# A decoder block: where weights are rounded and decoded, and who copies two transposed tiles

**Trace summary.** The page is one execution under the profiler, slowest core; times in us unless marked ns, Lnnn a source line. Parts: engine busy times, 40 slices in busy tenths (PEclk is TensorE's granted clock), DMA queues, the critical chain, the costliest instruction groups (busy, mean ns, idle before and its releaser), DMA issues.

```text
span 1206.3 us, 13337 instructions
## 1 busy us (share of the span) xinstructions
PE 943.4 (78%) x4476; PEld 450.4 (37%) x4476; DVE 809.5 (67%) x1487; ACT 595.0 (49%) x995; POOL 312.9 (26%) x288
## 2 busy tenths in 40 slices
PE   5912565513235899989989998998999899999997
PEld 1311232201112444434444443444444345444443
DVE  5498987648898678587667858766785864843111
ACT  1457898634544654555465455546445434442220
POOL 2006664102202133123213312321331232121120
PEclk9955867756656999999999999999999999999999
DMA  9773653161201011200110020012001001000000
GB/s 334 291 145 126 214 183 107 52 227 52 70 18 35 18 36 46 80 13 4 41 65 1 18 79 10 1 38 67 1 18 45 10 1 53 18 1 27 9 1 35
DMA packets 48275, 78.07 MB, mean 65 GB/s; under 512 B 13845, under 2 KB 14997, under 8 KB 48208
## 3 DMA queue, kind: packets, MB, share of 16 engines
q1 hardware_dynamic: 40400, 64.59, 16.2%
q0 software_dynamic: 7808, 12.64, 3.7%
HBM read 72.96 MB, written 14.71 MB: 73 GB/s over the span
## 4 chain that ended last, share of the span: by engine, by line
PE 28%; DVE 23%; ACT 15%; issue 11%; POOL 1%; DMA 1%; DVEq 0%; ACTq 0%; SPq 0%; POOLq 0%
PE psum L1622 5%; PE psum L1620 5%; PE psum L1621 5%; DVE hidden L1225 4%; PE psum L1604 3%; PE psum L1605 3%; PE psum L1607 3%; PE psum L1640 2%; ACT L1449 2%; DVE sum_v L1184 2%; ACT silu L1449 2%; ACT inverse L1432 2%; DVE kt L1192 2%; DVE shared_u L1242 2%; ACT L1432 1%
## 5 line engine op out<-in xcount | busy, mean ns | idle before, releaser
L1604 PE MATMUL psum<-xh,w_gu_h 128*128 128x512 f16 x704 | 272.0, 386 | 44.7 <-DVE hidden L1225 35.4
L1605 PE MATMUL psum<-xlo,w_gu_h 128*128 128x512 f16 x704 | 273.1, 388 | 0.0
L1124 POOL TENSOR_TENSOR hidden_l<-hidden,hidden_h 128x512 f16<-128x512 f32 x88 | 112.8, 1281 | 396.0 <-ACT hidden_h L1453 396.0
L1607 PE MATMUL psum<-xh,w_gu_l 128*128 128x512 f16 x704 | 185.5, 387 | 0.0
L1225 DVE SCALAR_TENSOR_TENSOR hidden<-psum,kd,silu 128x512 f32<-128x512 f32 x88 | 65.5, 744 | 156.4 <-ACT silu L1449 156.4
L1453 ACT ACTIVATE hidden_h<-hidden 128x512 f16<-128x512 f32 x88 | 55.5, 630 | 199.2 <-DVE hidden L1225 199.2
L1620 PE MATMUL psum<-w_d,hidden_h 128*128 128x512 f16 x352 | 133.4, 379 | 0.0
L1621 PE MATMUL psum<-w_d,hidden_h 128*128 128x512 bf16 x352 | 133.4, 379 | 0.0
L1622 PE MATMUL psum<-w_d,hidden_l 128*128 128x512 f16 x352 | 133.4, 379 | 0.0
L1604 PEld LDWEIGHTS psum<-xh,w_gu_h 128*128 128x128 f16 x704 | 69.8, 99 | 136.3 <-DVE hidden L1225 46.4
L1607 PEld LDWEIGHTS psum<-xh,w_gu_l 128*128 128x128 bf16 x704 | 70.5, 100 | 87.8 <-issue 8.5
(11 more groups left out here) (303 smaller groups left out, 1677.6 us busy)
## 6 DMA issues: line engine op xcount, KB each, us to landing
arena<-in_x SPq DMA_DIRECT2D x8, 1024.0 KB, 9.4
x_ring<-in_x SPq DMA_DIRECT2D x8, 1024.0 KB, 6.0
vT<-in_ctx SPq DMA_DIRECT2D x32, 256.0 KB, 3.1
out<-hidden SPq DMA_DIRECT2D x32, 256.0 KB, 2.0
slot_rows<-arena SPq DMA_DIRECT2D x8, 768.0 KB, 3.6
arena<-in_xT SPq DMA_DIRECT2D x4, 1024.0 KB, 10.2
w_d<-in_Wd SPq DMA_DIRECT2D x6, 512.0 KB, 13.7
w_d<-in_Wg SPq DMA_DIRECT2D x2, 1024.0 KB, 8.6
```

Of the source, the lines that this page charges most:

```text
L1124: pool.tensor_tensor(hl[:, j, :], h[:, j % 2, :], hh[:, j, :], ALU.subtract).then_inc(hl_ready, 1)
L1604: pe.matmul(bank(2 * b + n), p.w_gu_h[:, k, a], xh[:, k, :], start=(k == 0), stop=False)
L1605: pe.matmul(bank(2 * b + n), p.w_gu_h[:, k, a], xlo[:, k, :], start=False, stop=False)
L1607: mm = pe.matmul(bank(2 * b + n), p.w_gu_l[:, k, a], xh[:, k, :], start=False, stop=(k == KH - 1))
```

**Timings so far.**

| | before |
|---|---|
| median of three executions | 1210.69 us (1209.84 to 1211.33) |
| profiled execution: its own time | 1208.03 us |
| profiled execution: its span | 1206.3 us |
| busy: TensorE, VectorE, ScalarE, GpSimd | 943.4, 809.5, 595.0, 312.9 us |
| last logits of group 7 by TensorE; expert masks ready | 58.9; 70.7 us |
| last work of VectorE in the first block; the second block begins | 234.3; 245.5 us |
| first feed-forward product | 385.0 us |
| VectorE and ScalarE busy, 120 to 200 us | 70.2 and 70.6 of 80 us |
| TensorE busy, 500 to 1100 us | 566.9 of 600 us |
| splitting the down scales (L162 to L164) | 0.89 + 0.83 + 1.49 us |
| one `down` step (L168 to L193) | 0.43 + 0.50 + 0.69 + 0.69 + 0.69 us |
| one weight set: rounding by VectorE, signs by ScalarE | 2.2; 3.0 us |

**Task.**

```python
x = x + mixture(ln(x))       # 8 routed experts, top 2, capacity 384 rows each, and one shared expert
x = x + wkv(ln(x), ctx)      # per channel and sequence: a decaying running sum, (e1*aa + e2*v) / (e1*bb + e2)
x = x + ffn(ln(x))           # rms-normalised result

def _mlp(x, wg, wd, ng, nd):                 # each expert, shared one too: 512 -> 2*256 -> 512
    g, u = split(_bitlinear(x, wg, ng))
    return _bitlinear(silu(g) * u, wd, nd)   # x: rms norm, rounded to 8 bits by its row's maximum
                                             # w: rounded to -1, 0, 1 by the mean of abs(w)
def ffn(x):                                  # 512 -> 2*1408 -> 512, weights of 4 bits, scales per 128 inputs
    gate, up = split(x @ (fp4(gate_up_packed) * scales))
    y = (silu(gate) * up) @ (fp4(down_packed) * scales)
    return y / sqrt(mean(y * y) + 1e-6)
```

**Change tried.** The parts of the first block that work on x have two equal chunks in place of three quarters and one quarter; only groups 1 and 3 are turned on the chip, the other six load x transposed (two more loads of 1 MB). VectorE does the statistics of groups 4 to 7 behind the first chunk's choice. Three weight sets are rounded and signed ahead of the first expert (the first and the other two around `shift_logits`, the third set's signs behind `probabilities`), and sets 3 and 4 inside the loop. The gathers of one expert share one semaphore. The words and scales of the down weights and the first x of the second block have places of their own (`middle`, `late`) and are loaded by the end of the first block; VectorE splits the scales and does steps 0 and 1 of `down` at that block's end, and the other steps one iteration earlier. The copies `shared_qT` and `shared_q2T` from PSUM go from VectorE to ScalarE. The buffers `xg`, `gain_up`, `hidden_h`, `hidden_l`, `scale_low` and `scale_high` move into `middle` and `late`.

```diff
         unit = self.p.units[:, m, :]
-        dve.wait_ge(self.total, m + 1)
+        dve.wait_ge(self.total, m + 1 if m >= self.FRONT else 3 if m < 3 else self.FRONT)
         dve.tensor_scalar(unit, total, 1e-5, None, ALU.max).then_inc(self.united, 1)
...
+    CHUNKS = ((0, NT // 2), (NT // 2, NT))
+    TURNED = (1, 3)
     UNDERFLOW = 87.3
...
+        xg = p.middle[:, 0:held].rearrange("p (r j h) -> p r j h", r=RING, h=H)
         cols = [a[:, 0:NT * S].bitcast(BF16).rearrange("p (n c s) -> p n c s", n=NT, c=2)
...
+        gain_up = p.middle[:, held:held + 2 * H].rearrange("p (a h) -> p a h", a=2)
         gain_down = sb("ex_gain_down", [P, 2, F], F32)
...
-        turned_by = lambda g: max(g, 0) // 2 * KH
+        turned_by = lambda g: KH * sum(1 for a in TURNED if a < g)
+        loads_to = lambda g: sum(1 for a in range(g % XS, g + 1, XS) if a not in TURNED)
         x_turns = [p.psum[:, b, :] for b in (4, 5)]
...
                     sp.dma_start(x_ring[:, s, :, :], x_view[:, g * G:(g + 1) * G, :]).then_inc(x_in[s], 16)
-                    if g % 2:
+                    if g in TURNED:
                         return
                     wait(sp, logits_done, g - XS + 1)
-                    sp.dma_start(xT_ring[:, s, :, :], xT_view[:, :, g * N:(g + 1) * N]).then_inc(xT_in[s // 2], 16)
+                    sp.dma_start(xT_ring[:, s, :, :], xT_view[:, :, g * N:(g + 1) * N]).then_inc(xT_in[s], 16)
 
...
                             sets.sp_load(sp, m)
+                    if r == E - 2:
+                        sp.wait_ge(qT_psum, E * ST)
+                        sp.dma_start(dec_d.low, t["d_scale_rows"]).then_inc(w_in, 16)
+                        sp.dma_start(dec_d.words, t["d_words"]).then_inc(w_in, 16)
+                    if r == E - 1:
+                        sp.wait_ge(p.decoded, dec.GATE_UP_STEPS)
+                        sp.dma_start(p.late[:, 0:G * H].rearrange("p (j h) -> p j h", h=H), x_view[:, 0:G, :]).then_inc(p.x_first, 16)
...
                             out=nr[:, r, j, :], out_offset=None, in_=p.norm_rows,
                             in_offset=bass.IndirectOffsetOnAxis(ap=at, axis=0),
-                            bounds_check=z.TOK - 1, oob_is_err=False).then_inc(gathered[r][j], 16)
+                            bounds_check=z.TOK - 1, oob_is_err=False).then_inc(gathered[r], 16)
 
                 def power(e):
...
                 statistics(3)
-                statistics(4)
-                statistics(5)
                 dve.wait_ge(const, N_CONST)
                 squares_of(0)
                 choose(0)
-                statistics(6)
                 factors_of_norms(0)
-                statistics(7)
+                for g in range(R // 2, R):
+                    statistics(g)
                 squares_of(1)
+                factors_of_norms(1)
                 choose(1)
-                factors_of_norms(1)
 
                 flat = lambda a: a.rearrange("p e t -> p (e t)")
...
                 dve.tensor_copy(p.token_of[:, :], idf[:, 1, :]).then_inc(token_ready, 1)
-                for m in range(sets.FRONT):
-                    sets.dve_round(dve, m, set_total(m))
-
                 wide = lambda v, e: v.unsqueeze(2).to_broadcast([P, NT, e])
...
 
+                sets.dve_round(dve, 0, set_total(0))
                 shift_logits()
+                sets.dve_round(dve, 1, set_total(1))
+                sets.dve_round(dve, 2, set_total(2))
...
                         hidden(r + 1)
-                    if late(r + 5):
-                        dve.wait_ge(q2T_ready, 2 * r + 2)
+                    if r + 5 < sets.N:
+                        wait(dve, q2T_ready, 2 * r + 2)
...
                     chunk()
+                dve.wait_ge(w_in, 64)
+                dec_d.split(dve, kdec, 1, 5 * H)
+                dec_d.down(dve, kdec, 0)
+                dec_d.down(dve, kdec, 1)
 
             @block.scalar
...
                 for g in range(R):
-                    if g % 2:
+                    if g in TURNED:
                         turns_of_x(g)
...
                     sets.act_sums(act, m)
-                for m in range(sets.FRONT):
-                    sets.act_sign(act, m)
+                sets.act_sign(act, 0)
+                sets.act_sign(act, 1)
                 probabilities()
+                sets.act_sign(act, 2)
                 for r in range(-2, E):
                     if live(r):
...
                         quantised_hidden(r)
-                    if late(r + 4):
+                    if 3 <= r + 4 < sets.N:
                         sets.act_sign(act, r + 4)
...
                     pe.wait_ge(sets.ready, 2 * (e + 1))
-                    pe.wait_ge(sets.united, sets.FRONT)
                     for j in range(ST):
                         pe.wait_ge(qT_ready, e * ST + j + 1)
...
                 onehots(1).then_inc(tabled, 1)
+                pe.wait_ge(sets.united, 3)
                 sets.pe_total(pe, 3, set_total(3))
...
         h = sb("hidden", [P, 2, N], F32)
-        hh = sb("hidden_h", [P, KI, N], F16)
-        hl = sb("hidden_l", [P, KI, N], F16)
+        hh = p.middle[:, 0:KI * N // 2].bitcast(F16).rearrange("p (k n) -> p k n", n=N)
+        hl = p.middle[:, KI * N // 2:].bitcast(F16).rearrange("p (k n) -> p k n", n=N)
...
-        flat = lambda a, first, count: a[:, :, :].rearrange("p k n -> p (k n)").bitcast(I32)[:, first:first + count]
-        words, scales = 5 * H // 2, 5 * H // 2
-        dec = Decoder(z, p, flat(hh, 0, words), flat(hh, words, scales).bitcast(F16), flat(hl, 0, scales).bitcast(F16),
-                      flat(hl, scales, 3 * H // 2), flat(hl, scales + 3 * H // 2, 3 * H // 2))
         lift = sb("lift", [P, 2, KH], F32)
...
 
-                load_x(0)
-                sp.dma_start(dec.low, t["d_scale_rows"]).then_inc(p.w_in, 16)
-                sp.dma_start(dec.words, t["d_words"]).then_inc(p.w_in, 16)
                 for g in range(1, SLOTS_X):
                     load_x(g)
                 for c_ in range(KH):
...
                         factors_down(s)
+                    if i == -3:
+                        dec.down(dve, kdec, 2)
                     if i == -2:
-                        dec.down(dve, kdec, 1)
-                    if i == -1:
-                        dec.down(dve, kdec, 3)
+                        dec.down_tail(dve, kdec, 0)
...
                                 weighted(w, 3)
-                        if step == 3 and live(s):
-                            shared_q2T(s)
...
                     if i == -3:
-                        dec.down(dve, kdec, 0)
+                        dec.down(dve, kdec, 3)
                     if i == -2:
-                        dec.down(dve, kdec, 2)
-                    if live(n):
-                        shared_qT(n, 0)
-                        shared_qT(n, 1)
+                        dec.down_tail(dve, kdec, 1)
                     if live(f):
                         result(f, 0)
                     if live(s):
...
                             low(w, 2 * m - 1)
-                        if i == -1 and m == 2:
-                            dec.down_tail(dve, kdec, 0)
-                            dec.down_tail(dve, kdec, 1)
                         if live(f):
...
                 dve.wait_ge(vec_ready, 6)
-                dve.wait_ge(p.w_in, 64)
-                dec.split(dve, kdec, 1, 5 * H)
                 for i in range(-3, R + 1):
...
                                        accum_out=sf[:, 6, j:j + 1]).then_inc(s_sq, 1)
+
+                def shared_qT(g, pair):
+                    act.wait_ge(s_qT, 2 * g + pair + 1)
+                    wait(act, s_up, g * G)
+                    act.activation(qT[:, 2 * pair:2 * pair + 2, :, :].rearrange("p j k c -> p (j k c)"),
+                                   bank(pair).bitcast(BF16), ACT.Copy).then_inc(s_qTr, 1)
+
+                def shared_q2T(g):
+                    act.wait_ge(s_q2T, g + 1)
+                    wait(act, s_down, g * G)
+                    act.activation(q2T[:, :, :, :].rearrange("p j k c -> p (j k c)"), bank(4).bitcast(BF16),
+                                   ACT.Copy).then_inc(s_q2Tr, 1)
...
                             quantise_hidden(s)
+                        if step == 3 and live(s):
+                            shared_q2T(s)
                         if step == 6 and live(n):
...
                         square(f, 0)
+                    if live(n):
+                        shared_qT(n, 0)
+                        shared_qT(n, 1)
                     for m in (1, 2):
                         if live(w):
```

More of the change, by code:

```diff
@@ L154 @@
     DOWN_STEPS = 3 + 4 * 5 + 8 + 3
+    DOWN_FIRST = 3 + 2 * 5
     def __init__(self, z, p, words, low, high, mag, sgn):
@@ L207, in down_tail, with build_mixture @@
             k(dve.tensor_tensor(self.p.w_d_l[:, 8:11, :], v, blocks(self.low), ALU.mult))
-def build_mixture(nc, z, t, p, sets, dec):
+def build_mixture(nc, z, t, p, sets, dec, dec_d):
```

(50 more changed lines are left out.)

13 lines of the change are left out of this document (1 added, 12 removed).

**Effect.** The kernel now needs 1.6% less time.

| | before | after |
|---|---|---|
| median | 1210.74 us (1209.84 to 1211.33, 4 runs) | 1190.86 us (1189.08 to 1191.85, 4 runs) |
| ratio | | 0.9843, 95% interval 0.9826 to 0.986 |
| profiled execution: own time, span | 1208.03, 1206.3 us | 1191.85, 1190.1 us |
| first block ends (VectorE's first instruction of the second) | 245.6 us | 246.2 us |
| first feed-forward product | 385.0 us | 372.9 us |

The account below looks back on a forecast made before the run. It took VectorE's waits and work to delay the seam and TensorE to bound the steady part. Seam -11, front -1 and steady part +1 from 1210.7 gave about 1199.7 us, range 1191 to 1207.

Parts of the forecast that it names:

- The seam between the two blocks: Between first and second block: moved down weights and tails save 12 us, less 1 for the longer ScalarE.
- the shared expert's gain: Start of the second block: this VectorE product starts near 251 instead of 257.79, 6.6 us earlier.
- the down tails: Last filling iteration: about 5.6 us of VectorE ahead of TensorE's awaited product; moved one iteration up, 5.6 us less.
- The front: Before and in the expert loop: first expert starts 3.5 us earlier, moved rounds and signs leave 1 us of gain.
- the copies of the shared expert's tiles: Steady part, bound by TensorE: copies of down inputs stand among ScalarE's gates and add 1 us in all.
- In the filling, too, the copies: Filling: VectorE loses about 2 us of copies, ScalarE pays 1.08 us each, a table load is exposed: no net gain.
- The rival with a time of about 1217 us: Steady part and expert loop: exposed ScalarE copies delay silu and the hidden product; kernel gets slower, chance 0.05.

**Why the prediction had the direction and the largest step right, and the size too small.**

The forecast was 1199.7 us, in a range from 1191 to 1207; the kernel takes 1190.86 us, 0.14 us below the range, with 19.9 us gained where 11 were forecast.

The main cause of the measured gain is the move of the 4-bit down weights: their load and first decoding steps go from the start of the second block, where the pipeline fills behind VectorE, into the end of the first, and the last steps (the tails) out of the last filling iteration. Alone it took the kernel from 1208.56 to 1196.82 us, a ratio of 0.9906, and it shortened the stretch between the first block's end and the first feed-forward product from 139.4 to 126.5 us.

- The seam between the two blocks was said to bring 12 us less 1 for ScalarE's longer copies. The mechanism is as told: the shared expert's gain starts 5.7 us after the first block instead of 12.2, and the down tails no longer stand ahead of the product that TensorE waited 9.24 us for; with the tails put back alone the changed kernel took 1197.14 us instead of 1189.94 to 1190.86. The tails were taken for 5.6 us of VectorE; they ran 6.1 us (377.87 to 383.96), and put back they lengthen the filling by 6.3 to 6.5 us. With the 6.5 us of the earlier gain that makes, within 0.1, the 12.7 us by which the filling is shorter in the profile: a miss of 1.7.
- The front was said to bring 3.5 us at the first expert and to lose all but 1 in the loop. Alone it led by 6.6 us at the first expert, 2.0 at the eighth, and brought 1.3 us of time by its ratio to the kernel before (0.9989, 1206.97 against 1208.56 us). The signs of two weight sets, 3.04 us of ScalarE each, had stood ahead of the first expert and came back between the second and the fourth.
- The step that failed is the last: the copies of the shared expert's tiles were said to cost 1 us in the steady part, as ScalarE needs longer for each and has its gates there. They shorten it. An iteration takes 105.2 to 105.35 us instead of 105.8, and the six iterations up to the seventh group's first product are 2.4 us shorter in the changed kernel, 2.8 us with the copies moved alone. With the copies given back to VectorE alone the changed kernel takes 1196.78 us instead of 1189.94. The prediction weighed ScalarE's cost and did not ask which engine had no idle time where the copy stands. VectorE ran without a gap for 13 us around its copy of 0.68 us, and two hidden products that ScalarE and then TensorE wait for came 0.64 us later by it. ScalarE's copy, 1.0 us, falls where ScalarE then waits 4 us for the next hidden product.
- In the filling, too, the copies were said to bring nothing. In the changed kernel they bring 2.1 us there (128.6 against 126.5). With the copies on VectorE it is busy for 102.8 us of that stretch, with them on ScalarE for 97.6, while TensorE has 41 to 42 us of work in it; that the filling waits for VectorE is argued from these sums.

In the profiled pair the steps add up so: the seam 12.7 us, the front -0.6, and 4.1 from the first feed-forward product to the end, of which 2.4 are the copies and 1.7 the seventh iteration, which ran at a granted clock of 1.00 instead of 0.98. This last part is not shown to come from the change, as both lengths of that iteration occurred with the copies on either engine. The sum is 16.2 us; the medians are 19.9 us apart, and where the other 3.7 lie is open.

The rival with a time of about 1217 us needed ScalarE's copies to be exposed by 2 us in each iteration and the expert loop to give back 3 us more than it gained; neither happened. Its own terms add up to 1218.7 us (1210.7 less 11 for the seam, plus 16 and 3).

A copy of 128x1024 takes ScalarE 1.006 us and VectorE 0.680 us (medians in the traces after and before). The Trainium skill, page "ScalarE: Activation LUTs", section "What ACT_TABLE_LOAD costs", gives 186 ns and 0.833 ns an element for an activation with immediate scale and bias, which makes an estimate of 1.04 us for 1024 elements; the trace agrees within 0.04 us. The Trainium skill's page "Perfetto Trace Analysis", section "Optimizing Scalar/DVE Operations", says that offloading work to ScalarE may make sense where VectorE is saturated, although VectorE is faster where it has a performance mode; the 6.8 us of the copies agree with it, for a stretch of saturation that the 67% of VectorE's busy time over the whole span does not show.

What stays open: the first block of kernels with the old front ended at 245.6, 249.4 and 249.6 us in three profiled executions, that of kernels with the new one at 243.6 to 246.2 in five. How much of the front's gain lies in that spread was not tried. Nor was the seam's 6.5 us taken apart: the words of the down weights now land before they are needed, where VectorE waited 6.73 us for them, and 3.3 us of splitting moved as well, and no run moved the one without the other.

**What to carry to other kernels.**

Work that must be done once, and that sits where a pipeline fills, belongs into the tail of the stage before, where its engine idles; ask of each place where it may stand what its engine waits for next, since the same 6.1 us of tails were free in one iteration and cost their full length in the next (6.3 to 6.5 us of filling). When a copy may go to either of two engines, compare not its two durations but the idle time of each engine around it: a shorter copy on an engine without a gap costs more than a longer one on an engine that waits. And a lead won ahead of a loop by moving work into it lasts, for the most part, only until the loop has done that work: 6.6 us at its start were 2.0 at its eighth step.

**What the runs showed of the hardware.**

The same 16 products of 128x512, the shared expert's first, took 4.1 to 4.2 us in two profiled executions and 5.4 to 5.7 us in six, according to when in them the granted clock went from 0.50 (1.2 GHz) to 1.00 (2.4 GHz); before them TensorE had done nothing for 19.7 to 26.5 us but the 16 transposes directly ahead. Starting that burst 1.6 us earlier, with only the front changed (267.24 instead of 268.85 us), ended it hardly earlier, at 272.94 against 273.04 us: the clock rose at about 271.4 us in the one (estimated from a mean of 0.82 over 270 to 274 us) and at 270 in the other. So a lead of one or two microseconds can vanish in the clock. The seventh iteration of the steady part shows the same in small. It took 97.4 to 97.65 us in four profiled executions, at a mean granted clock of 0.98, and 95.95 to 95.98 us in the four others, at 1.00, with the copies on either engine in both groups. With the front alone (copies on VectorE), and below it with the tails put back (copies on ScalarE), in windows of busy us of TensorE, weight loads, VectorE, ScalarE and GpSimd, then the clock:

```profile
1016.00:1111.95 95.95, 91.07 (x442) 43.95 (x444) 52.26 (x80) 42.16 (x62) 17.40 (x16) 1.00 0.07 23
```

```profile
1005.52:1102.92 97.40, 92.51 (x442) 44.36 (x444) 53.28 (x80) 42.16 (x62) 16.85 (x16) 0.98 0.07 22
```

In earlier iterations the clock made no such difference: the second and third with the front alone took 105.80 and 105.46 us at 1.00, those of the kernel before 105.79 us each at 0.98.
